# Transposes of probabilities and centred rows: TensorE against SyncE's transposing transfers

**Profile.** How to read it: one execution, slowest core, us unless ns; L and a number is a source line. 1 busy time by engine, 2 the same in 40 slices (tenths; PEclk the granted TensorE clock), 3 DMA queues, 4 the chain that set the end, 5 groups by cost and what they waited for, 6 DMA issues and landing times.

```text
span 322.2 us, 5942 instructions; the slowest of 8 cores (321.0 to 322.2 us)
## 1 busy us (share of the span) xinstructions
PE 308.6 (96%) x2024; PEld 147.9 (46%) x2024; DVE 185.8 (58%) x367; ACT 138.6 (43%) x240; POOL 58.3 (18%) x57
## 2 busy tenths in 40 slices
PE   6899999999999999999999999998999999989991
PEld 2344444445444454544444455544444554544541
DVE  0033529714899956684033655769346569858555
ACT  1022400014668475544333276445225656404674
POOL 7900000500062448025300000220320000000000
PEclk9999999999999999999999999999999999999998
DMA  4999999999996902964200001422500010220015
GB/s 27 157 146 135 142 177 163 183 168 237 220 170 119 249 3 75 142 205 167 67 2 0 0 2 54 144 65 77 187 2 0 2 49 19 102 95 1 3 65 195
DMA packets 9532, 32.37 MB, mean 100 GB/s; under 512 B 1184, under 2 KB 1184, under 8 KB 9120
## 3 DMA queue, kind: packets, MB, share of 16 engines
q0 software_dynamic: 5040, 16.78, 32.4%
q1 hardware_dynamic: 4320, 14.96, 14.4%
q10 hardware_dynamic: 144, 0.26, 0.2%
HBM read 38.29 MB, written 8.39 MB: 145 GB/s over the span
## 4 chain that ended last, share of the span: by engine, by line
PE 83%; DMA 5%; issue 3%; DVE 3%; ACT 3%; POOL 1%; DVEq 0%; ACTq 0%; POOLq 0%
PE pb L417 17%; PE pb L301 17%; PE pb L457 15%; PE pb L334 9%; PE pb L218 9%; PE pb L209 6%; DMA x_fm<-xt 5%; PE pb L291 4%; PE pb L430 2%; PE pb L394 2%; PE pb L357 1%; ACT sq_out L617 1%; PE pb L373 1%; DVE ssum L821 1%; POOL wv_sb L1116 1%
## 5 line engine op out<-in xcount | busy, mean ns | idle before, releaser
L1100 POOL TENSOR_TENSOR xr<-xr,bo_rows 128x1024 f32<-128x1024 f32 x16 | 38.9, 2444 | 119.1 <-DMA xr<-x 89.3
L417 PE MATMUL pb<-wo_sb,ao_sb 128*128 128x512 bf16 x256 | 56.9, 379 | 1.2 <-DVE ao_sb L847 1.2
L457 PE MATMUL pb<-swt_sb,rc_fm 128*128 128x512 bf16 x248 | 55.5, 379 | 0.0
L545 ACT ACTIVATE k_fm<-pb,bcol_sb 128x512 bf16<-128x512 f32 x28 | 18.9, 686 | 56.8 <-PE pb L291 32.9
L301 PE MATMUL pb<-x_fm,wk_sb 128*128 128x512 bf16 x192 | 43.1, 379 | 0.0
L417 PEld LDWEIGHTS pb<-wo_sb,ao_sb 128*128 128x128 bf16 x256 | 24.5, 98 | 29.6 <-issue 1.6
L457 PEld LDWEIGHTS pb<-swt_sb,rc_fm 128*128 128x128 bf16 x248 | 23.8, 98 | 26.4
L602 ACT ACTIVATE sq_out<-xr,negmean 128x1024 bf16<-128x1024 f32 x16 | 18.4, 1148 | 33.3 <-DVE rc_tm L873 33.3
L884 DVE SCALAR_TENSOR_TENSOR xr<-pb,negmean,xr 128x512 f32<-128x512 f32 x30 | 22.2, 750 | 14.9 <-PE pb L457 14.9
L847 DVE SCALAR_TENSOR_TENSOR ao_sb<-pb,bcol_sb 128x512 bf16<-128x512 f32 x32 | 19.8, 682 | 18.9 <-PE pb L394 18.9
L209 PE MATMUL pb<-wv_sb,x_fm 128*128 128x512 bf16 x128 | 28.4, 379 | 1.8 <-DMA wv_sb<-wv 1.2
(11 more groups left out here) (78 smaller groups left out, 312.0 us busy)
## 6 DMA issues: line engine op xcount, KB each, us to landing
y<-xr SPq DMA_DIRECT2D x15, 512.0 KB, 3.3
xr<-x SPq DMA_DIRECT2D x12, 512.0 KB, 4.6
x_fm<-xt POOLq DMA_DIRECT2D x8, 256.0 KB, 20.3
wv_sb<-wv POOLq DMA_DIRECT2D x8, 256.0 KB, 18.7
wq_sb<-wq POOLq DMA_DIRECT2D x4, 512.0 KB, 29.4
wk_sb<-wk POOLq DMA_DIRECT2D x4, 512.0 KB, 45.6
wo_sb<-wo POOLq DMA_DIRECT2D x1, 2048.0 KB, 63.4
xr<-x POOLq DMA_DIRECT2D x4, 512.0 KB, 26.3
```

What stands on the lines that cost most here:

```text
L417: mm = e.matmul(pb[j % 4][:, :], ao[:, s * D + kk * 128: s * D + (kk + 1) * 128], wo[:, kk * D + hf * 512: kk * D + (hf + 1) * 512], start ...
L457: mm = e.matmul(pb[j % 4][:, :], rcf[:, s * D + kk * 128: s * D + (kk + 1) * 128], swt[:, kk * D + hf * 512: kk * D + (hf + 1) * 512], sta ...
L545: e.activation(dst[:, j * GTOK:(j + 1) * GTOK], pb[j if g == 0 else j % 4][:, :], AF.Identity, bias=bcol[:, b0 + j:b0 + j + 1], scale=1.0) ...
L1100: e.tensor_tensor(xr[:, sl * D:(sl + 1) * D], xr[:, sl * D:(sl + 1) * D], bob[:, :], ALU.add).then_inc(s_xb, 1)
```

**Old kernel.**

- time, median of 3 runs: 323.24 us (323.08 to 323.5)
- profiled execution: its time, its span on the slowest core: 323.78 us, 322.2 us
- spans of the 8 cores, granted clock: 321.0 to 322.2 us, 0.993 to 0.997
- PE busy (2024 matmuls): 308.6 us, 96%
- DVE, ACT, POOL busy: 185.8, 138.6, 58.3 us (58%, 43%, 18%)
- chain that ended last, by engine: PE 83%, DMA 5%, issue 3%, DVE 3%, ACT 3%
- queue of GpSimd's transfers (software), queue of SyncE's (hardware): 16.78 MB, 14.96 MB

**Reference program.**

```python
# x: (8, 2048, 1024) f32; heads H = 8, dk = 128, attention inside blocks of 64 tokens
q = (x @ Wq + bq).reshape(B, 32, 64, 8, 128)          # k, v alike
scores = einsum('bnqhd,bnkhd->bhnqk', q, k) * dk ** -0.5
probs  = softmax(scores)
attn   = einsum('bhnqk,bnkhd->bnqhd', probs, v).reshape(B, 2048, 1024) @ Wo + bo
x = layernorm(x + attn)
x = layernorm(x + x @ sign(W_ffn).T)
```

**Patch.** The 128 + 64 transposes on TensorE go, and with them the identity matrix, ScalarE's `rc_out` and VectorE's `probs_out`. SyncE issues a transposing transfer from SBUF to SBUF in their place, one of 128x512 bf16 (128 KB) for each tile's probabilities and one of 128x1024 bf16 (256 KB) for each tile's centred rows. On SyncE's queue they stand among the stores and the loads of x; the loads of x tiles 4 to 7 now stand behind group 0's transposes. On TensorE group 0's first attention outputs stand after the same six units of K as before, those of the middle groups after K's first four units, those of the last group after V's tiles 0 to 2, with V's tile 3 behind them. GpSimd's additions of `bo` come later and the load of the last group's x earlier.

```diff
-            def probs_transpose(g, s):
-                t = 4 * g + s
-                if t == 0:
-                    e.wait_ge(s_ident, 2)
-                if s % 2 == 0:
-
-                    e.wait_ge(s_sub, 4 * g + 2 + s // 2 + 1)
-                e.wait_ge(s_prb, t + 1)
-                bank = pb[6 + s // 2].bitcast(BF16)
-                for pair in range(4):
-                    mm = e.transpose(
-                        bank[:, (s % 2) * 512 + pair * 128:
-                             (s % 2) * 512 + (pair + 1) * 128],
-                        prb[:, s * 512 + pair * 128: s * 512 + (pair + 1) * 128],
-                        ident[:, :])
-                mm.then_inc(s_pt, 1)
-
...
             def attnout(g, s):
                 t = 4 * g + s
-                e.wait_ge(s_dpt, t // 2 + 1)
+                e.wait_ge(s_prT[s], 16 * (g + 1))
                 for j in (2 * s, 2 * s + 1):
                     got_v(e, g, j)
-                if s == 1:
-
-                    e.wait_ge(s_dpt, 2 * g + 2)
-                elif s > 1:
+                if s < 2:
+
+                    e.wait_ge(s_sub, 4 * g + 2 * s + 2)
+                else:
                     e.wait_ge(s_dao, 2 * (t - 2) + 2)
                 for h in range(H):
...
-            def rc_transpose(g, s):
-                e.wait_ge(s_rc, 4 * g + s + 1)
-
-                e.wait_ge(s_dao, 2 * (4 * g + (2 if s < 2 else 3)) + 2)
-                bank = pb[4 + s].bitcast(BF16)
-                for c in range(NCH):
-                    mm = e.transpose(
-                        bank[:, c * 128:(c + 1) * 128],
-                        rcb[:, s * D + c * 128: s * D + (c + 1) * 128],
-                        ident[:, :])
-                mm.then_inc(s_pr, 1)
-
...
             def ffn(g, s):
                 t = 4 * g + s
                 if t == 0:
                     e.wait_ge(s_sign, NCH)
-                e.wait_ge(s_art, t + 1)
+                e.wait_ge(s_rcT[s], 16 * (g + 1))
...
-                    k(1, 0, 2)
-                    probs_transpose(g, 0)
-                    probs_transpose(g, 1)
-                    k(1, 2, 4)
-                    probs_transpose(g, 2)
-                    probs_transpose(g, 3)
-                    k(1, 4, 6)
+                    k(1, 0, 6)
...
-                    probs_transpose(g, 0)
-                    probs_transpose(g, 1)
-                    k(g + 1, 0, 2)
-                    probs_transpose(g, 2)
-                    probs_transpose(g, 3)
-                    k(g + 1, 2, 4)
+                    k(g + 1, 0, 4)
...
-                    probs_transpose(g, 0)
-                    probs_transpose(g, 1)
-                    v(g, 2)
-                    probs_transpose(g, 2)
-                    probs_transpose(g, 3)
-                    v(g, 3)
+                    for s in range(3):
+                        v(g, s)
                     attnout(g, 0)
                     attnout(g, 1)
+                    v(g, 3)
                     oproj(g, 0)
                     attnout(g, 2)
                     attnout(g, 3)
...
                 oproj(g, 2)
-                rc_transpose(g, 0)
                 oproj(g, 3)
-                rc_transpose(g, 1)
                 for s in range(4):
                     ffn(g, s)
                     if g == NG - 2 and s % 2 == 1:
                         scores(g + 1, s - 1)
                         scores(g + 1, s)
-                    if s < 2:
-                        rc_transpose(g, s + 2)
...
-            def rc_out(t):
-                s = t % 4
-                e.wait_ge(s_pr, t + 1)
-                e.copy(rcf[:, s * D:(s + 1) * D],
-                       pb[4 + s].bitcast(BF16)[:, :]).then_inc(s_art, 1)
...
-            def probs_out(t):
-
-                s = t % 4
-                e.wait_ge(s_pt, t + 2)
-                e.tensor_copy(prT[:, s * 512:(s + 2) * 512],
-                              pb[6 + s // 2].bitcast(BF16)[:, :]).then_inc(s_dpt, 1)
...
-
-            e.wait_ge(s_wf[NCH // 2 - 1], 16)
-
-            e.wait_ge(s_dq1, 8)
-            for t in range(4, NX):
-                load_x(t)
-            for t in range(NT - 1):
+            def probs_transpose(t):
+                s = t % 4
+                e.wait_ge(s_prb, t + 1)
+                e.dma_start(
+                    bass.AP(prT, s * 512, [[4 * 512, 128], [128, 4], [1, 128]]),
+                    prb[:, s * 512:(s + 1) * 512].rearrange(
+                        "p (c f) -> p c f", c=4),
+                    transpose=True).then_inc(s_prT[s], 16)
+
+            def rc_transpose(t):
+                s = t % 4
+                e.wait_ge(s_rc, t + 1)
+                e.dma_start(
+                    bass.AP(rcf, s * D, [[4 * D, 128], [128, 8], [1, 128]]),
+                    rcb[:, s * D:(s + 1) * D].rearrange(
+                        "p (c f) -> p c f", c=8),
+                    transpose=True).then_inc(s_rcT[s], 16)
+
+            def store(t):
                 sl = t % NX
                 if t < NT - 3:
                     e.wait_ge(s_out, t + 1)
@@ -1068,9 +1008,51 @@
                     e.wait_ge(s_aout, t - (NT - 3) + 1)
                 e.dma_start(y_h[t * 128:(t + 1) * 128, :],
                             xr[:, sl * D:(sl + 1) * D]).then_inc(s_y[sl], 16)
-                if t + NX < NT:
-                    e.wait_ge(s_y[sl], 16)
-                    load_x(t + NX)
+
+
+            for t in range(4):
+                probs_transpose(t)
+            for t in range(4):
+                rc_transpose(t)
+
+            e.wait_ge(s_dq1, 8)
+            for t in range(4, NX):
+                load_x(t)
+            for g in range(NG):
+                t = 4 * g
+                if g == 0:
+                    for s in range(4):
+                        store(t + s)
+                    for s in range(4):
+                        probs_transpose(t + 4 + s)
+                elif g == 1:
+                    store(t)
+                    store(t + 1)
+                    probs_transpose(t + 4)
+                    probs_transpose(t + 5)
+                    store(t + 2)
+                    probs_transpose(t + 6)
+                    store(t + 3)
+                    probs_transpose(t + 7)
+                elif g == 2:
+                    store(t)
+                    probs_transpose(t + 4)
+                    probs_transpose(t + 5)
+                    store(t + 1)
+                    probs_transpose(t + 6)
+                    probs_transpose(t + 7)
+                    store(t + 2)
+                    store(t + 3)
+                else:
+                    for s in range(3):
+                        store(t + s)
+                    continue
+                if g < 2:
+                    for s in range(4):
+                        e.wait_ge(s_y[(t + s) % NX], 16)
+                        load_x(t + NX + s)
+                for s in range(4):
+                    rc_transpose(t + 4 + s)
...
+            e.wait_ge(s_pk, 16)
             e.wait_ge(s_rc, 4)
-            for t in range(4, NX):
+            load_xt(3)
+
+            e.wait_ge(s_prb, 8)
+            for t in range(4, 12):
                 add_bo(t)
-
-            e.wait_ge(s_pk, 16)
-            load_xt(3)
-            for t in range(NX, NT):
+            e.wait_ge(s_prb, 12)
+            for t in range(12, NT):
                 add_bo(t)
...
```

More of the change, by code:

```diff
@@ L59, in build_program @@
         swt = sb("swt_sb", [128, NCH * D], BF16)
-        ident = sb("ident", [128, 128], BF16)
         bcol = sb("bcol_sb", [128, 24], F32)
@@ L127, in build_program @@
         s_wo, s_bcol, s_bo = sem("wo_in"), sem("bcol_in"), sem("bo_in")
+        s_prT = [sem(f"probsT_in{i}") for i in range(4)]
+        s_rcT = [sem(f"rcT_in{i}") for i in range(4)]
         s_pv, s_pq, s_pk = sem("pe_v"), sem("pe_q"), sem("pe_k")
-        s_ps, s_pt, s_pao = sem("pe_scores"), sem("pe_probsT"), sem("pe_ao")
-        s_po, s_pr, s_pf = sem("pe_oproj"), sem("pe_rcT"), sem("pe_ffn")
+        s_ps, s_pao = sem("pe_scores"), sem("pe_ao")
+        s_po, s_pf = sem("pe_oproj"), sem("pe_ffn")
         s_av, s_aq, s_ak = sem("act_v"), sem("act_q"), sem("act_k")
-        s_exp, s_art = sem("act_exp"), sem("act_rcT")
+        s_exp = sem("act_exp")
         s_sq1, s_sq2 = sem("act_sq1"), sem("act_sq2")
@@ L142, in build_program @@
         s_aq1, s_dq1 = sem("act_q1_rest"), sem("dve_q1")
-        s_sub, s_prb, s_dpt = sem("dve_sub"), sem("dve_probs"), sem("dve_probsT")
+        s_sub, s_prb = sem("dve_sub"), sem("dve_probs")
         s_dao, s_r1, s_rc = sem("dve_ao"), sem("dve_r1"), sem("dve_rc")
@@ L147, in build_program @@
         s_zero = sem("dve_zeros")
-        s_ident, s_xb = sem("pool_ident"), sem("pool_x_bo")
+        s_xb = sem("pool_x_bo")
         def got(e, j, g, s_act, s_dve_):
@@ L350, in scores @@
                         got_k(e, g, 7)
-                    e.wait_ge(s_art, 4 * (g - 1) + s + 1)
                 for h in range(H):
@@ L479, in pe_program @@
```

(17 more changed lines are left out.)

**Predicted.** TensorE was taken to set the time (busy 308.6 of 322.2 us): 10.8 us of transposes and a 1.23 us wait, together 12.0 us, leave 311.2 us; 1 us for waits gives 312.2 us, between 310 and 323 us.

**Outcome.** New time over old: 1.0111, so slower.

| | before | after |
|---|---|---|
| time, median | 323.37 us (323.08 to 323.91, 4 runs) | 327.1 us (326.28 to 327.66, 4 runs) |
| ratio to the kernel before | | 1.0111, 95% interval 1.0086 to 1.0137 |
| spans of the 8 cores, profiled execution | 321.0 to 322.2 us | 322.0 to 326.1 us |
| granted clock | 0.993 to 0.997 | 0.971 to 0.976 |

A forecast was written before the change was run, and what follows sets the result against it.

The forecast's parts named there:

- 24 pieces of 0.45 us: TensorE's stream: 16 sets of eight centred-row transposes and 8 pairs of tiles' probability transposes leave, saving 10.8 us.
- the sum: Whole kernel: 10.8 us of transposes plus the 1.23 us wait, together 12.0 us gone, giving 311.2 us before waits.
- The last group's wait of 1.23 us: Last group, TensorE waiting for the attention output: should go, since V's last tile now stands between; 1.23 us.
- four may take 4.5 us each: Centred rows before each group's FFN: a group's four transfers may take about 4.5 us each before TensorE waits.
- The rival: Each group's centred rows: 256 KB transfers, one after another at 6.5 us, 7 us wait per group, 339 us; slower 0.23.
- 128 KB take 4.2 us: Group 0's probabilities, weights still filling the DMA engines: 4.2 us per 128 KB transfer, so two just fit.
- 1 us for waits: Group 0's probability transfers and elsewhere: an allowance of 1 us for waits, raising 311.2 to 312.2 us.

**Why the prediction was wrong.**

The main cause: group 0's transposing transfers shared the DMA engines with loads that GpSimd's queue had under way (the last FFN weights and group 2's x). The first, 128 KB, landed after 24.0 us where the median of all sixteen was 2.5 us; with those loads held back, and nothing else changed, it took 2.6 us. TensorE stood 13.0 us in front of the first attention output, and its granted clock fell to 0.50 (1.2 GHz), which cost another 2.4 us. With group 0's probabilities alone put back on TensorE both went, and the kernel took 312.45 us instead of 327.1 us.

- *TensorE sets the time, and 24 pieces of 0.45 us leave its stream: 10.8 us.* Right. With group 0's two pieces (0.9 us) put back, the kernel is 10.7 us faster than before by the medians (323.13 to 312.45 us), close to the 312.2 us forecast for the whole change, so the rest of the sum held.
- *The last group's wait of 1.23 us goes.* Right: no wait stands there any more. A wait of 0.96 us for the softmax in group 2, left out of the sum, went too.
- *A transfer of centred rows has about 9 us and four may take 4.5 us each.* Right in the main: 3.1 us median for 256 KB. Group 0's fourth took 8.3 us, with a load of GpSimd's issued 0.5 us behind it and one of SyncE's 1.3 us behind it, and caused the one wait of 0.2 us.
- *The rival: a slow transposing transfer in every group, 339 us.* It did not come. From group 1 on no transpose was waited for; what made the kernel slower was in group 0 alone.
- *In group 0, 128 KB take 4.2 us, since 512 KB of SyncE took 16.8 us there.* This step failed. The place was right, the term was sized wrong: 24.0 us against 4.2 us. I had taken a quarter of the time for a quarter of the bytes, from one plain transfer issued at 64 us. But beside these loads the transfer did not pay by its bytes: in the first 4 us not one of its packets moved. Holding back the load of x alone brought 24.0 us to 13.7 us and the wait to 2.7 us; holding back the weights too brought 2.4 to 2.6 us for each of the four.
- *1 us for waits in group 0 and elsewhere.* It was 13.0 us of wait and 2.4 us of slower work behind it. The clock was not in the sum at all: K's next two units took 5.5 us instead of 3.45 us, at a granted clock of 0.50.

The Trainium skill's page "Advanced Engine Details and Errata", section X-Bar Transpose (TRN2), says that transpose DMAs are as fast as regular DMAs. This case's trace comes near that only for transfers with the engines to themselves (256 KB in 3.1 us, against 2.4 us for a plain store of 256 KB), and not beside a load: 24.0 us for 128 KB. The Trainium skill's page "DMA: Bandwidth & Descriptors", section Rules for kernel authors, says in a row on transposes that corrupt each other's data that a transpose next to ordinary DMAs "needs nothing". That is about the data; in time, here, it needed the loads out of the way.

What stays open: by what order of service the packets of the transposes wait, why they take up to 0.48 us each as the load runs out, and why a later load of the same size slowed four of them to 3.8 to 7.7 us only. Whether loads of a hardware queue do the same was not tried; the one row on it is group 1's first transposing transfer in the changed kernel, which took 5.1 us beside a store of SyncE's own queue, with no packet of GpSimd's queue in the window.

**What to carry to other kernels.**

Moving transposes from a full TensorE to transposing transfers paid where little else used the DMA engines: 128 KB landed in 2.5 us and 256 KB in 3.1 us (medians), and apart from group 0's probabilities TensorE waited once, for 0.2 us. With those kept on TensorE the kernel was 10.7 us faster than before. Look at the DMA share of the very stretch before moving them (it was 1.01 to 1.06 from 80 to 92 us in the kernel before), don't size them by bytes there, and where loads fill the engines leave the transposes on TensorE: keeping 0.9 us of them there was worth 14.6 us. A load moved out of the way must not land beside the next transposes: held back behind the probabilities, the loads slowed the centred rows to 9.3 to 9.9 us (median of four) on four of the eight cores.

**What the runs showed of the hardware that I had not expected.**

- A transposing transfer beside loads of the software queue took up to ten times its time alone (24.0 against 2.4 us). The load suffered far less: the same 1 MB of x, behind the same weights, took 27.8 to 30.4 us over the cores of the changed kernel, 26.4 to 28.5 us in the kernel before, and 23.9 to 26.5 us where only group 0's probabilities were back on TensorE.
- The packets of a transposing transfer have no fixed price: 0.03 us each from 88 to 92 us with the load at full pace, 0.48 us from 104 to 106 us with 4 packets of the load left, 0.03 us again once it had landed.
- SyncE's issue of one of these transfers took about 1.2 us against 0.34 us for a plain store, and one issue in group 0 held the queue for 10.15 us.
- The clock stayed low beyond the wait. PE's last matmul before it ended at 94.9 us and the next began at 107.93 us; the granted clock was 0.91 from 96 to 100 us, 0.50 to 112 us, 0.88 to 116 us and 1.00 from 116 to 145 us. With a wait of 2.7 us in its place, the clock was at 0.50 too, from 98 to 100 us.
